# A software-pipelined two-layer kernel: its loop over turns written out as one straight program

**Profiler page.** One profiled execution on the slowest core, in us unless ns is written; L12 is line 12 of the kernel. 1 busy time (PEld: TensorE's weight loads), 2 busy tenths in 40 slices (PEclk: granted clock), 3 DMA queues, 4 the chain that ended last, 5 costly groups with the idle time before them and its releaser, 6 DMA issues. The chain is left out here.

```text
span 846.4 us, 12934 instructions
## 1 busy us (share of the span) xinstructions
PE 706.0 (83%) x4422; PEld 418.4 (49%) x4422; DVE 610.1 (72%) x1083; ACT 409.4 (48%) x832; POOL 396.6 (47%) x475
## 2 busy tenths in 40 slices
PE   5378768898889889997989888988898799876678
PEld 2244435445644565455645564456554564444235
DVE  1763475887869786969598677978697859744692
ACT  1225332763568254845385446815582438432532
POOL 6641322572449323952476344923393028411561
PEclk7679968999999999999999999999999999968898
DMA  5321200440035104420144013500442014000410
GB/s 132 85 97 61 98 25 21 153 160 9 26 129 168 51 0 133 130 107 0 53 166 147 5 39 127 173 27 1 152 131 85 1 34 158 26 0 7 146 55 7
DMA packets 41221, 66.12 MB, mean 78 GB/s; under 512 B 8041, under 2 KB 30398, under 8 KB 38846
## 3 DMA queue, kind: packets, MB, share of 16 engines
q1 hardware_dynamic: 39006, 64.58, 23.3%
q10 hardware_dynamic: 2176, 1.05, 0.4%
HBM read 57.68 MB, written 7.86 MB: 77 GB/s over the span
## 5 line engine op out<-in xcount | busy, mean ns | idle before, releaser
L769 POOL TENSOR_TENSOR shared<-u,bcrow 128x512 f32<-128x512 f32 x128 | 207.9, 1658 | 103.1 <-DVE u L1141 69.4
L1056 DVE TENSOR_REDUCE mx<-ps_s 128x2 f32<-128x512 f32 (+1 forms) x192 | 126.9, 685 | 68.3 <-PE ps_s L1195 66.4
L1195 PE MATMUL ps_s<-stack_mem 72*128 72x128 bf16 (+3 forms) x1024 | 138.9, 252 | 28.8 <-DVE mx L1056 16.8
L1152 DVE TENSOR_TENSOR_SCAN shared<-ps_f,shared 128x512 f32<-128x512 f32 x128 | 150.9, 1210 | 15.9 <-PE ps_y L1195 9.0
L1195 PE MATMUL ps_y<-shared,ident 128*128 128x512 f32 (+1 forms) x288 | 124.3, 566 | 12.3 <-DVE shared L1161 10.9
L924 ACT ACTIVATE ps_f<-delta,amat 128x255 f32<-128x255 f32 x256 | 110.2, 475 | 36.7 <-DVE shared L1152 22.6
L1195 PEld LDWEIGHTS ps_s<-stack_mem 74*128 74x128 bf16 (+1 forms) x1024 | 80.8, 100 | 90.3 <-DVE mx L1056 32.1
L1195 PE MATMUL ps_y<-zero_bf 128*128 128x512 bf16 x419 | 118.6, 396 | 1.2 <-DVE zero_bf L997 1.1
L861 ACT ACTIVATE probs<-ps_s 128x512 f32<-128x512 f32 x192 | 104.4, 596 | 20.0 <-PE ps_s L1195 20.0
L732 POOL TENSOR_TENSOR rstd<-mv,cst 128x2 f32<-128x2 f32 x32 | 6.2, 195 | 174.5 <-DVE mv L977 174.5
L1195 PEld LDWEIGHTS ps_y<-shared,ident 128*128 128x128 f32 x288 | 51.5, 193 | 58.7 <-issue 34.3
(11 more groups left out here) (213 smaller groups left out, 1060.0 us busy)
## 6 DMA issues: line engine op xcount, KB each, us to landing
bcrow<-bc_dram SPq DMA_DIRECT2D x64, 512.0 KB, 4.2
stack_mem<-stack_dram SPq DMA_DIRECT2D x96, 192.0 KB
stack_dram<-parts SPq DMA_DIRECT2D x24, 256.0 KB, 2.3
x_tm<-in_L_attn_x_dram ACTq DMA_DIRECT2D x8, 128.0 KB, 2.1
xb<-in_L_attn_x_dram SPq DMA_DIRECT2D x8, 128.0 KB, 2.2
out_dram<-y_out SPq DMA_DIRECT2D x8, 128.0 KB, 2.0
fmem<-in_L_attn_conv_w_dram SPq DMA_DIRECT2D x1, 512.0 KB
lmem<-in_L_ffn_W_dram SPq DMA_DIRECT2D x2, 256.0 KB
```

What stands on the lines that cost most here:

```text
L769: G.tensor_tensor(bx[:, j % 2, c], u[:, c].unsqueeze(1).to_broadcast([P, 2, T]), bcrow[:, j % RING, 0], ALU.mult).then_inc(bx_sb, 1)
L1056: V.tensor_reduce(mx[:, a, min(i, 1), hd[0]:hd[-1] + 1:2], ps_s[:, n % 2].rearrange("p (h n) -> p h n", h=len(hd)), AX.X, ALU.max).then_in ...
L1152: V.tensor_tensor_scan(hs[:, j % HB, c].rearrange("p n t -> p (n t)"), ps_f[:, c, :], bx[:, j % 2, c].rearrange("p n t -> p (n t)"), 0.0, ...
L1195: return nc.tensor.matmul(o, lhsT, rhs, start=start, stop=stop, **kw)
```

**Starting point.**

| what | value |
|---|---|
| time, median of 3 (lowest to highest) | 845.85 us (844.6 to 849.32) |
| span of the profiled execution | 846.4 us, 12934 instructions |
| TensorE matmuls busy | 706.0 us, 83% |
| TensorE weight loads busy | 418.4 us, 49% |
| VectorE busy | 610.1 us, 72% |
| ScalarE busy | 409.4 us, 48% |
| GpSimd busy | 396.6 us, 47% |
| mean granted TensorE clock | 0.929 |

**Computes.**

```python
# L0 attention, per batch: 16 heads of width 8, two causal softmaxes mixed by a gate
std = softmax(mask(q @ k.T * scale)) @ v
geo = softmax(mask(read_lines @ J(write_lines).T * inc_scale)) @ geo_v
out = ((1 - gate) * std + gate * geo) @ out_w + out_b
# L0 ffn: fp4 block quantization of activations and weights
h = silu(fp4(x) @ fp4(w_gate).T) * (fp4(x) @ fp4(w_up).T);  out = fp4(h) @ fp4(w_down).T
# L1 mamba: RMS norm, in_W, causal convolution of 4, silu; delta, B, C; 16 states
h_t = exp(delta_t * A) * h_(t-1) + delta_t * B_t * x_t      # a scan over 256 steps
out = (silu(g) * sum_n(h_t * C_t)) @ out_W + out_b + x
# L1 ffn: W1, W2 with a low-rank update made of 16 tokens of the batch itself, gelu between
```

**Modification.** The tables of times are replaced by strings in which each letter is one step of a stream. The helper that sorted the steps, the loop, and the clearing of the chains' semaphores go; a stream now passes from one batch to the next by itself. Every count is a constant. The four streams of zero matmuls become one, whose number of steps is the number of letters. One wait is added to the `ffn` steps of VectorE. The streams keep the order that they had on each engine.

```diff
-PLAN = {
...
-EDGE = {
...
+ORDER = {
+    "sp": """
+        ppppppppcpccpccppppppcccrrrrrcrcrprrplpccclppprrrrrccrrrrpplpccclppprrrrrccrrrrpplpccclppprrrrrc
...
-    def restart(self):
-        self.eng.sem_clear(self.sem)
-        self.count = 0
-
-
-def interleave(streams):
...
+class Stream:
+
+
+    def __init__(self, steps, batches=range(BATCH)):
+        self.steps, self.batches, self.now = steps, iter(batches), None
+
+    def step(self):
+        if self.now is None:
+            self.now = self.steps(next(self.batches))
+            next(self.now)
+        if next(self.now, DONE) is DONE:
+            self.now = None
...
-        def run(eng, chain, name, streams, setup=None):
-
-            def turn(k):
-                if chain:
-                    chain.restart()
-                plan = (EDGE.get(k, PLAN) if isinstance(k, int) else PLAN)[name]
-                interleave([(plan[stream.__name__], stream(k + ahead)) for stream, ahead in streams
-                            if stream.__name__ in plan and (not isinstance(k, int) or 0 <= k + ahead < BATCH)]
-                           + [(plan["setup"], setup()) for _ in range(1) if setup and isinstance(k, int) and k == -1])
-            for k in range(-2, 1):
-                turn(k)
-            with eng.Fori(1, BATCH - 3) as k:
-                turn(k)
-            for k in range(BATCH - 3, BATCH + 1):
-                turn(k)
+        def run(name, **streams):
+
+            streams = {letter: Stream(*s) if isinstance(s, tuple) else Stream(s) for letter, s in streams.items()}
+            for letter in "".join(ORDER[name].split()):
+                streams[letter].step()
...
             def ffn(b):
 
                 yield
+                if not is_first(b):
+                    dve.wait_ge(conv_ps, b * 2)
                 yield from quantize(flat(xq[:]), flat(x1[:]), T // BLK, T, xq_sb, xqT, flat(xq[:]))
...
-            def warm(b):
-
-                for _ in range(WARM_LAST if is_last(b) else WARM):
-                    yield
-                    if not is_first(b):
-                        pe.wait_ge(yg_sb, b)
-                    zero_step()
...
+            def warm(_):
+                yield
+                if scanned[0] and not summing[0]:
+                    pe.wait_ge(yg_sb, scanned[0])
+                zero_step()
```

More of the change, by code:

```diff
@@ L24 @@
 RING, HB = 4, 3
-POOL_HC = ()
-WARM, WARM_FILL, WARM_LAST, WARM_LATE, WARM_UP = 21, 10, 30, 16, 10
+WARM_UP = 10
 H1 = 512
@@ L37 @@
 LN_SHIFT = 20
-PLAN = {
[L41 to L95, removed]
-}
@@ L97 @@
-EDGE = {
[L98 to L124, removed]
[3 rows of a table removed]
[L128 to L169, removed]
[3 rows of a table removed]
-            "norm": [2, 4.3, 6],
-            "ffn": [10.6, 12.3, 18.8, 19.9, 32.9, 36.6],
-            "mamba": [46.3, 48, 48.1, 49, 55.3, 57.8, 58],
-            "scan": [69.7, 73.3, 76.9, 80.6, 85.5, 88.8, 93.8, 97, 97.5],
-            "norm_std": [87.8],
-            "warm": [6.2, 6.3, 6.4, 10.5, 19.6, 22.8, 22.9, 31, 33.5, 39.5, 40.5, 41.5, 42.5, 46, 46.1, 46.2, 53.5,
-                     60.5, 61.5, 62.1, 88],
-        },
-    },
-    BATCH - 1: {
-        "sp": {
-            "lora_ffn": [28.8, 48.7],
-            "rows": [71.4, 73.5, 73.8, 74.2, 74.5, 84, 87.6, 91.2, 94.9],
-        },
-        "pool": {
-            "lora_ffn": [18.7, 36.5],
-            "mamba": [45.8],
-            "products": [68.6, 69.9, 70.9, 72.2, 73.5, 74.8, 77.1, 78.4, 80.7, 82, 84.4, 85.7, 88, 89.3, 91.7, 93],
-            "norm": [8.2],
-            "ffn": [42.8, 45.7],
-            "mamba_out": [15.2],
-        },
-        "act": {
-            "norm": [9],
-            "lora_ffn": [18.9, 31.9],
-            "ffn": [22.1, 27.6, 38],
-            "mamba": [48.7, 54.9, 56.4, 56.9, 62.9, 64.4],
-            "scan": [66.7, 67.4, 71.1, 72.2, 74, 75.2, 77.6, 81, 81.2, 82.4, 84.9, 86.1, 87.9, 88, 90.3, 91.5],
-        },
-        "dve": {
-            "mamba_out": [1, 7.9, 9.4],
-            "norm": [3.1, 6.2, 10],
-            "ffn": [10.1, 11.1, 11.6, 13.2, 14, 21.9, 24.7, 25.6, 26.7, 28.5, 36.6, 38.3],
-            "lora_ffn": [17.3, 20.7, 30.4, 32.1],
-            "mamba": [41.5, 54.2, 60.9, 61.9],
-            "scan": [64.8, 66, 67.3, 68.4, 69.6, 70.9, 72, 73.2, 74.5, 75.7, 76.8, 78.1, 79.3, 80.5, 81.8, 82.9,
-                     84.1, 85.4, 86.6, 87.8, 89.1, 90.2, 90.8, 91.4, 105.5],
-        },
-        "pe": {
-            "norm": [-0.5, 1.7, 3.6],
-            "mamba_out": [5.4],
-            "lora_ffn": [11.7, 14.6, 18.6, 24.1, 27.3, 27.4],
-            "ffn": [15.4, 18.1, 19, 22.2, 33, 36.7],
-            "mamba": [36.8, 36.9, 37, 37.1, 40.4, 40.5, 42.8],
-            "scan": [67.7, 71.3, 75, 78.6, 82.3, 85.9, 89.5, 92.7, 93.2],
-            "warm": [1.6, 4.7, 7.8, 10.9, 14, 17.1, 20.2, 23.3, 26.4, 29.5, 32.6, 35.7, 38.8, 41.9, 45, 48.1, 51.2,
-                     54.4, 57.5, 60.6, 63.7, 66.8, 69.9, 73, 76.1, 79.2, 82.4, 85.4, 88.5, 91.6],
[L220 to L226, removed]
-            "lora_ffn": [13.1, 31.4],
-            "mamba_out": [11.8],
-        },
-        "act": {
-            "lora_ffn": [13.3, 21.8],
-        },
-        "dve": {
-            "mamba_out": [11.1, 13.8, 13.9],
-            "lora_ffn": [14, 22.1, 33.2, 35],
-        },
-        "pe": {
-            "mamba_out": [0.9],
-            "lora_ffn": [5.6, 7.7, 7.8, 7.9, 8, 8.8],
-            "warm_late": [1.5, 2.7, 3.9, 5.1, 7.5, 8.7, 9.6, 9.7, 12.3, 13.5, 14.7, 15.8, 19.3, 20.5, 21.7, 22.9],
-        },
-    },
-}
@@ L244 @@
-SPLIT = {"pe": 8}
+ORDER = {
+    "sp": """
+        ppppppppcpccpccppppppcccrrrrrcrcrprrplpccclppprrrrrccrrrrpplpccclppprrrrrccrrrrpplpccclppprrrrrc
+        crrrrpplpccclppprrrrrccrrrrpplpccclppprrrrrccrrrrpplccclrrrrrccrrrrllrrrrrrrrrll
+    """,
+    "pool": """
+        ppppxcpppcpcnpppffpmcuuuuuuuuuuuuuuuucnpoplplffcpmuuuuuuuuuuuuuuuucnpoplplffcpmuuuuuuuuuuuuuuuuc
+        npoplplffcpmuuuuuuuuuuuuuuuucnpoplplffcpmuuuuuuuuuuuuuuuucnpoplplffcpmuuuuuuuuuuuuuuuucnollffcmu
+        uuuuuuuuuuuuuuunollffmuuuuuuuuuuuuuuuuoll
+    """,
+    "act": """
+        ppppppppppxxpcpxppppppcccccccccccccccccccccccccccpppnpppfpfppfmmmmmmccsscccccscscccsscccssccccss
+        cccssccccsscsscpnppppplfpflpfpmmmmmmscsccccsccscsccscscsccccsscccscscccccsscsscpnppppplfpflpfpmm
+        mmmmscsccccsccscsccscscsccccsscccscscccccsscsscpnppppplfpflpfpmmmmmmscsccccsccscsccscscsccccsscc
+        cscscccccsscsscpnppppplfpflpfpmmmmmmscsccccsccscsccscscsccccsscccscscccccsscsscpnppppplfpflpfpmm
+        mmmmscsccccsccscsccscscsccccsscccscscccccsscsscnlfflfmmmmmmscsccccsccscsccscscsccccsscccscsccccc
+        sscssnlfflfmmmmmmssssssssssssssssll
+    """,
+    "dve": """
+        ppxxxxxxxxcpcpxccccccccccccccccccccccccNcccncnnfffffccpcpcfcffffcccfcfcmccccccmccccccmmsssssssss
+        ssssssssssssssssNonccnoccnofffffccpclcplcfffffcclcfcflcmcccmccccccccmcmsssssssssssssssssssssssss
+        NonccnoccnofffffccpclcplcfffffcclcfcflcmcccmccccccccmcmsssssssssssssssssssssssssNonccnoccnofffff
+        ccpclcplcfffffcclcfcflcmcccmccccccccmcmsssssssssssssssssssssssssNonccnoccnofffffccpclcplcfffffcc
+        lcfcflcmcccmccccccccmcmsssssssssssssssssssssssssNonccnoccnofffffccpclcplcfffffcclcfcflcmcccmcccc
+        ccccmcmsssssssssssssssssssssssssNonccnoccnofffffccclclcfffffcclcfcflcmcccmccccccccmcmsssssssssss
+        ssssssssssssssNonnoonfffffllfffffllffmmmmsssssssssssssssssssssssssooollll
+    """,
+    "pe": """
+        ppppppppxxpxpppcpccwccccccccwcpcccccwccccwccccccwcccccwcccccccwcccccccccwcccccccccwcNwpccppnccnp
+        nwwwccppwffcccfwfpccwwwfwcfccwwcwwcwwwmcmmmwcccmcccmmccwcccwwcccccccccccsccccssccccccccsccccccsc
+        Nwssssncpcnpnpcpcopwcwcwpwlwlfcfcwclffwlpccllfcfcccwwwwwwwwmwcmmmccmcmmccwccccwcccwccwcccccccccs
+        ccsccccsccwccccccccccscssssNsncpcnpnpcpcopwcwcwpwlwlfcfcwclffwlpccllfcfcccwwwwwwwwmwcmmmccmcmmcc
+        wccccwcccwccwcccccccccsccsccccsccwccccccccccscssssNsncpcnpnpcpcopwcwcwpwlwlfcfcwclffwlpccllfcfcc
+        cwwwwwwwwmwcmmmccmcmmccwccccwcccwccwcccccccccsccsccccsccwccccccccccscssssNsncpcnpnpcpcopwcwcwpwl
+        wlfcfcwclffwlpccllfcfcccwwwwwwwwmwcmmmccmcmmccwccccwcccwccwcccccccccsccsccccsccwccccccccccscssss
+        Nsncpcnpnpcpcopwcwcwpwlwlfcfcwclffwlpccllfcfcccwwwwwwwwmwcmmmccmcmmccwccccwcccwccwcccccccccsccsc
+        cccsccwccccccccccscssssNsnccnnccowcwcwwlwlfcfcwclffwlccllfcfcccwwwwwwwwmwcmmmccmcmmccwccccwcccwc
+        cwcccccccccsccsccccsccwccccccccccscssssNsnwnnwowwlwlfwflfwfwlwllwwfwfmmmmwmmwmwwwwwwwwswswswswsw
+        wswswssowwwwlwllllwlwwwwwwwwww
+    """,
+}
@@ L256, in __call__ @@
         self.eng.wait_ge(self.sem, self.count)
-    def restart(self):
-        self.eng.sem_clear(self.sem)
-        self.count = 0
-def interleave(streams):
-    streams = [(iter(times), steps) for times, steps in streams]
-    for _, steps in streams:
-        next(steps)
-    due = [next(times) for times, _ in streams]
-    while any(t is not None for t in due):
```

(88 more changed lines are left out.)

**Predicted.** Turns 1 to 4 were taken as bound by TensorE and VectorE handing work to each other, not by sequencers. 845.85 - 1.2 + 1.1 gave 845.7 us; the prediction was 845 us, range 837.5 to 850.5 us.

**Outcome.** Run time went down by 0.52%.

| what | before | changed |
|---|---|---|
| median of 18 runs each | 846.84 us (839.44 to 855.48) | 844.38 us (836.54 to 853.02) |
| ratio, 95% interval | | 0.9948 [0.9925, 0.9972] |
| profiled execution, span | 846.4 us | 835.2 us |
| instructions in it | 12934 | 12155 |
| mean granted TensorE clock | 0.929 | 0.943 |

The ratio is taken over fast runs alone, which are those within 1.5% of the fastest of their own kernel, and two quick runs of the changed kernel (836.54 and 836.92 us) drew that line so low that its five longest (849.39 to 853.02 us) were left out, where the kernel before lost one (855.48 us). Over all 18 runs of each the means are 845.13 us changed and 847.29 us before, a ratio of 0.9975, with standard errors of 1.15 and 0.77 us. So the first question is whether there is a gain at all.

The account below looks back on a forecast made before the run.

Parts of the forecast that it names:

- half of what turn 5 seemed to say: Turns 1 to 4 written out: about half of the 2.1 us that the comparison suggested, added as +1.1 us.
- The loop's work, credited with 0.3 us a turn: Turns 1 to 4: removed register arithmetic, branches and semaphore clears save 0.3 us a turn on the path, 1.2 us in all.
- the prediction's way to 840 us: Turns 1 to 4: register work weighs over 1 us a turn, hidden by turn 5; faster by over 0.5% had chance 0.28.
- Turn 5, already written out: Turn 5 took 91.00 us, turns 1 to 4 averaged 90.48; four written-out turns would take 364.0 us, 2.1 more.
- Weight loads that start late with nothing released: Whole kernel: 47.2 us over 185 loads, 0.26 us each, showing part of the removed work, mostly behind other waits.
- The wait added to VectorE's `ffn` steps: VectorE, each batch: asks for a convolution ended some 50 us earlier, so costs one satisfied wait.
- More code is fetched: Instruction queue: longer code means more fetching, but its 0.36 MB took only 0.2% of the DMA engines.
- The way to slower: Turns 1 to 4: less steady straight code, all at 91.88 us, adds 5.6, ending at 851.4; slower by over 0.5%: 0.14.

**Why the prediction came out right, and where its steps failed.**

**The main cause of the measured outcome.** The change took away sequencer work that was nearly all hidden. A turn is one pass of the pipeline, about 90 us, cut here at VectorE's product that writes `y`, once a batch. At an equal granted clock of 0.98, turns 1 to 3 took 271.57 us with the loop, and 270.99 us in the changed kernel and 271.04 us with the loop alone written out. So the loop cost 0.53 to 0.58 us, under 0.1% of the kernel. The rest of the 0.5% first measured did not come back: measured again, the unedited changed kernel took 845.96 us against 845.77, a ratio of 0.9993 [0.9957, 1.0028], and the kernel before with its loop alone written out took 846.23 us against 845.64, a ratio of 1.0004 [0.9972, 1.0037]. Intervals this wide could still hide a gain of 0.3 to 0.4%; beside the clock, the turns show none.

**Where the loop's 0.5 us lay: at VectorE's turn edge.** These are the rows there in the kernel before (start us, us, idle before). The first is TensorE's last products into `ps_y`, which the product for `y` reads:

```profile
280.63 0.81 PE L1195 MATMUL ps_y<-shared,ident 128*128 128x256 f32 x3
...
280.99 0.42 DVE L1080 TENSOR_TENSOR cstd<-ps_n,rec 128x256 f32<-128x256 f32 x1
281.67 0.69 DVE L1167 TENSOR_TENSOR y<-ps_y,gsilu 128x512 f32<-128x512 f32 x1 [0.26 <-PE ps_y L1195]
```

and in the changed kernel, in its second profile:

```profile
280.82 0.81 PE L1005 MATMUL ps_y<-shared,ident 128*128 128x256 f32 x3
...
281.09 0.42 DVE L889 TENSOR_TENSOR cstd<-ps_n,rec 128x256 f32<-128x256 f32 x1
281.67 0.69 DVE L978 TENSOR_TENSOR y<-ps_y,gsilu 128x512 f32<-128x512 f32 x1 [0.16 <-PE ps_y L1005]
```

In the changed kernel VectorE starts `y` 0.04 us after TensorE's last product has ended (280.82 + 0.81 = 281.63), so TensorE released it. The profile models the ends of matmuls, but this lag is 0.04 us at every turn's start in all seven profiles without the loop. In the kernel before the product had ended at 280.63 + 0.81 = 281.44, and `y` started 0.23 us later: the view names TensorE, but VectorE's sequencer was late. Its records there are the branch back at 281.08, a move, the clear and a register operation from 281.40 to 281.62 us. At the other two edges with a branch back the lag is 0.22 and 0.20 us. Where the loop is left at the end of turn 4 the branch is not taken, and the lag is 0.04 us:

```profile
553.77 0.81 PE L1195 MATMUL ps_y<-shared,ident 128*128 128x256 f32 x3
...
554.62 0.69 DVE L1167 TENSOR_TENSOR y<-ps_y,gsilu 128x512 f32<-128x512 f32 x1
```

The three delays over 0.04 us add up to 0.53 us, which is what the turns lost. Turn 4 seems to have lost nothing: its 91.70 us, with two falls of the clock, stand beside 91.58 and 91.74 us of two written-out turns with falls at nearly the same places. That the delay at the edge is the whole cost is read from these equal sizes; no run took out the edge alone, so it is not shown by an experiment.

The rest of the loop's work ran while VectorE was busy or waiting. Among the trace's records, VectorE ran 237 register, branch and clear instructions in the loop, 9.97 us in all, and only 0.89 us of that lay in gaps just ahead of an operation. The Trainium skill's page "Perfetto Trace Analysis", in its section "DVE / Act Engine Instruction", says that once an instruction has been pushed into the wait queue the sequencer goes on to fetch and decode the next. The trace agrees: the branch back at 281.08 us begins while the 0.42 us product above runs.

**A forecast of about 845 us, no real difference: right, in part by luck.** The changed kernel took 844.38 us in the first series and 845.96 us in the second. The first series' ratio of 0.9948 lay just in "faster by over 0.5%", to which the prediction gave 0.28, and the second's 0.9993 in "within 0.5%", to which it gave 0.58. The sum was -1.2 us for the loop's work and +1.1 us for half of what turn 5 seemed to say. The runs showed about -0.55 us and nothing: one term twice too large and one that should not have been there cancelled.

**The loop's work, credited with 0.3 us a turn and 1.2 us in all, the rest hidden behind other waits: right in mechanism, twice too large.** The turns show 0.18 to 0.19 us in each of the three that end with a branch back. Had this work weighed over 1 us a turn, which was the prediction's way to 840 us, those three turns would have shown it.

**Turn 5, already written out, took 91.00 us against a mean of 90.48 for the loop's turns, so four written-out turns would take 2.1 us more: wrong.** This was the step that failed: it took TensorE's clock, and an edge, for the effect of the code. The mean was pulled down by turn 1, whose 88.75 us began at a GpSimd mark only 6.3 us ahead of the product for `y`, where the later marks stand 7.4 to 7.9 us ahead of it; cut at VectorE's product for `y` it is 90.32 us. So cut, the loop's turns took 90.32, 90.85, 90.40 and 91.70 us, a mean of 90.82, and turn 5 took 90.76: 0.2 us less over four turns, not 2.1 more. And turn 4, read as the loop's scatter, held twice the time at half clock (0.96 against 0.98). Turns with one fall, in the four kernels without the loop and without added register operations, take 90.1 to 90.25 or 90.7 us, by where the fall comes. The term should have been nothing, beside -0.55 us for the loop's work.

**Weight loads that start late with nothing released show part of the loop's work: wrong.** Those into `ps_y` stood at 47.2 us before, and 45.3 and 47.1 us in two executions of the changed kernel. A register operation ahead of each of TensorE's 989 steps gave a ratio of 1.0007 [0.9969, 1.0046] and turns of unchanged length (90.07 and 90.71 us). The loop's work was not paid on TensorE; VectorE is an engine on which such work is paid, for 648 such operations there gave 852.56 us against 845.64.

**The wait added to VectorE's `ffn` steps costs one satisfied wait a batch: right.** Without it the changed kernel took 844.58 us against 845.96 with it, which is within the noise, and two of its turns were equal to 0.02 us. Its profile has 12154 instructions against 12155, so that in all but one of the seven batches the wait is not even an instruction of its own.

**More code is fetched, at no cost: right as far as the turns show.** The instruction queue's bytes rose from 0.36 to 0.57 MB, and the written-out turns are not longer.

**The way to slower, all turns at 91.88 us, was no property of straight code.** It is a turn with twice the time at half clock; the loop showed it in one turn of four, and without the added wait the written-out kernel showed 91.76, 91.58 and 91.74 us in three turns running, all at 0.96.

**What to carry to other kernels.**

In this kernel register arithmetic and branches cost time where VectorE's sequencer wasn't ahead of its engine, and nearly nothing elsewhere: 0.5 to 0.6 us of 9.97 us. To find such places, compare when an operation starts with when its last input was ready; a wait that the view puts down to another engine can be the sequencer's own. The time of such instructions that lies in gaps says where to look, and not what it costs: 0.89 us in gaps went with 0.5 to 0.6 us, and 3.88 us, with a register operation ahead of each of VectorE's steps, with about 7 us. When turns of one kernel serve as a comparison, cut them at a mark on the binding engine and sort them by granted clock first; here that turned a reading of +0.5 us a turn into one of about -0.2 us. A gain of half a per cent with a clock that moves the time by more than one per cent needs a second series before it is believed: this one read 0.9948 and then 0.9993.

**What the runs showed of the hardware.**

TensorE's clock falls to its lower level (1.2 GHz) a different number of times in executions of one and the same program: two profiles of the changed kernel had mean granted clocks of 0.943 and 0.927, which is 2 x (1 - 0.943) x 835.2 = 95 us at half speed against 2 x (1 - 0.927) x 845.6 = 123 us, and spans of 835.2 and 845.6 us. One short fall adds 1.1 to 1.7 us to a turn of 89.0 us, two add about 2.7 us (91.6 to 91.8 us). In the five full turns of every profile each fall starts either 15 to 18 us or 31 to 34 us after the product for `y`. In turn 2 of the changed kernel's second profile TensorE stood idle for 1.22, 0.77 and 0.55 us in the last 7 us ahead of the fall; in turn 2 of its first profile it stood idle for 1.21, 0.78 and 0.56 us at the same steps, and the clock did not fall. The Trainium skill's page "TensorE: Matmul & The Clock Gate", in its Part 1, says that recent activity of TensorE sets this clock; what made it fall in one run and not in the next, none of these runs shows. Nor does the mean granted clock alone give the time: two runs of the kernel before took 850.21 and 848.17 us at 0.950 and 0.948.

A register operation takes a sequencer some 40 ns on VectorE and 32 ns on TensorE by the trace's records (26.02 us for 650; 31.7 us for 991), and cost the kernel 11 ns and nothing that the times show. A branch back that is taken has a record of 0.06 us on VectorE, and the next instruction followed 0.28 to 0.33 us after the branch had begun, at three edges; at the loop's exit, where it is not taken, the next followed after 0.09 us.
